# TensorE's order in a round of attention: the products with the values in one run of three groups and one of two

**Trace summary.** One profiled execution on the slowest core, in us unless ns is written; L12 is line 12 of the kernel. 1 busy time (PEld: TensorE's weight loads), 2 busy tenths in 40 slices (PEclk: granted clock), 3 DMA queues, 4 the chain that ended last, 5 costly groups with the idle time before them and its releaser, 6 DMA issues.

```text
span 320.4 us, 7016 instructions; the slowest of 8 cores (315.3 to 320.4 us)
## 1 busy us (share of the span) xinstructions
PE 281.2 (88%) x2240; PEld 195.4 (61%) x2240; DVE 179.8 (56%) x512; ACT 184.5 (58%) x581; POOL 122.7 (38%) x318
## 2 busy tenths in 40 slices
PE   0066789999999999999898889999999999999995
PEld 0034455566666666665455568688777787787673
DVE  4142656566677666667773452233566666665773
ACT  8015246566666677665565541326787786777771
POOL 3366242345555666645543375022033033033000
PEclk9999779999999999999999999999999999999997
DMA  3923554545554433334420000000000000000000
GB/s 97 239 78 84 124 107 95 122 117 126 129 128 88 85 76 74 75 73 92 84 47 4 0 0 8 0 0 3 1 2 12 0 13 10 3 11 12 0 13 24
DMA packets 28005, 18.10 MB, mean 56 GB/s; under 512 B 2912, under 2 KB 26336, under 8 KB 27968
## 3 DMA queue, kind: packets, MB, share of 16 engines
q1 hardware_dynamic: 27968, 17.64, 24.9%
HBM read 6.16 MB, written 0.66 MB: 21 GB/s over the span
## 4 chain that ended last, share of the span: by engine, by line
PE 61%; POOL 11%; DVE 9%; issue 7%; DMA 6%; SPq 3%; ACT 1%; POOLq 0%; DVEq 0%; ACTq 0%
PE bank L1426 5%; PE bank L1423 5%; PE bank L1439 4%; PE bank L695 4%; DMA X<-in_x 4%; PE bank L1025 3%; DVE negmax_a L565 3%; PE bank L722 3%; PE bank L1476 3%; PE bank L684 3%; PE bank L711 2%; PE bank L750 2%; PE bank L1398 2%; PE bank L1509 2%; PE bank L1397 2%
## 5 line engine op out<-in xcount | busy, mean ns | idle before, releaser
L565 DVE TENSOR_REDUCE negmax_a<-bank 128x4 f32<-128x512 f32 (+1 forms) x80 | 53.4, 670 | 27.5 <-PE bank L695 26.7
L498 ACT ACTIVATE pT_a<-bank 128x512 f32<-128x512 f32 (+1 forms) x80 | 47.8, 599 | 25.7 <-PE bank L711 25.7
L1211 ACT ACTIVATE p_l<-bank,negmax_l 128x116 f32<-128x116 f32 (+1 forms) x128 | 44.7, 355 | 7.7 <-DVE negmax_l L1277 6.6
L490 ACT ACTIVATE turned_a<-bank 128x512 fp32r<-128x512 f32 (+1 forms) x48 | 24.9, 529 | 33.0 <-PE bank L684 33.0
L1277 DVE TENSOR_REDUCE negmax_l<-bank 96x2 f32<-96x256 f32 (+1 forms) x64 | 26.2, 410 | 28.4 <-PE bank L1423 15.4
L695 PE MATMUL bank<-kB_a,turned_a 128*128 128x512 f32 x80 | 40.3, 510 | 1.1 <-DVE negmax_a L565 1.1
L722 PE MATMUL bank<-pT_a,vpad_a 128*32 128x128 f32 (+1 forms) x640 | 33.9, 285 | 0.2 <-DVE a_a L581 0.2
L711 PE MATMUL bank<-qB_a,turned_a 128*128 128x512 f32 (+1 forms) x80 | 29.6, 403 | 0.9 <-DMA qB_a<-mT_a 0.9
L722 PEld LDWEIGHTS bank<-pT_a,vpad_a 128*32 128x32 f32 (+1 forms) x640 | 12.7, 108 | 21.3 <-issue 16.6
L1211 ACT ACTIVATION_READ_ACCUMULATOR p_l<-bank,negmax_l 128x1 f32 (+1 forms) x128 | 25.1, 196 | 0.0
L1158 POOL COPY xpad_l<-X 128x160 f32<-128x160 f32 x8 | 2.6, 320 | 53.2 <-PE bank L1476 53.2
(11 more groups left out here) (181 smaller groups left out, 645.7 us busy)
## 6 DMA issues: line engine op xcount, KB each, us to landing
kB_a<-turned_a SPq DMA_DIRECT2D x64, 80.0 KB, 2.3
qB_a<-turned_a SPq DMA_DIRECT2D x64, 80.0 KB, 2.2
last_pack_sb<-in_last_pack SPq DMA_DIRECT2D x4, 340.0 KB, 3.9
ff_pack_sb<-in_ff_pack SPq DMA_DIRECT2D x4, 320.0 KB, 3.8
VEC<-in_vectors SPq DMA_DIRECT2D x1, 640.0 KB, 13.7
out<-yt_l SPq DMA_DIRECT2D x8, 80.0 KB, 1.6
qB_a<-mT_a SPq DMA_DIRECT2D x32, 10.0 KB
self_pack_sb<-in_self_pack SPq DMA_DIRECT2D x1, 480.0 KB, 7.5
```

The costliest lines, as they stand in the source:

```text
L490: act.activation(blocks.turned[:, j % T_BUFS, a:b, :], bank[:, 0:128 * (b - a)].rearrange("p (g n) -> p g n", n=N), ACT.Copy).then_inc(tur ...
L498: act.activation(pT[0:keys(j), n % RING, :], T[n % 2][0:keys(j), :], ACT.Exp, scale=scale).then_inc(p_ready, 1)
L565: dve.tensor_reduce(negmax[:, j % 2, 4 * g:4 * g + 4], src, AX.X, ALU.max, negate=True).then_inc(s_reduced, 1)
L1211: last = act.activation(p[0:rows, u, c, at:at + cols], S[c % 2][0:rows, at:at + cols], ACT.Exp, bias=negmax[0:rows, m:m + 1], accum_out=su ...
```

**Starting point.**

| | before |
|---|---|
| median of three runs | 321.35 us |
| the profiled execution | 322.12 us |
| its span on the slowest core (core 5) | 320.4 us |
| spans of the eight cores | 315.3 to 320.4 us |
| TensorE busy | 281.2 us (88%) |
| ScalarE / VectorE / GpSimd busy | 184.5 / 179.8 / 122.7 us |
| products with the values (line 722) | 640, 33.9 us busy |
| GpSimd waiting for means (line 123, VectorE), 40 to 190 us | 41.4 us |
| TensorE waiting for split maxima (line 702), 40 to 190 us | 5.2 us |

**Computes.**

```python
def _attn(x, ctx, wq, wk, wv, wo, bo, heads):
    ...
    sim = jnp.einsum('bhid,bhjd->bhij', q, k) * scale
    a = jax.nn.softmax(sim, axis=-1)
    out = jnp.einsum('bhij,bhjd->bhid', a, v)
    out = out.transpose(0, 2, 1, 3).reshape(b, n, heads * dh)
    return out @ wo + bo
...
h1 = _ln(x, n1_g, n1_b)
x = _attn(h1, h1, q1, k1, v1, o1_w, o1_b, heads) + x
h2 = _ln(x, n2_g, n2_b)
x = _attn(h2, context, q2, k2, v2, o2_w, o2_b, heads) + x
```

**Modification.** The five `weighted` groups stood one by one between other products: groups 0, 1, 2 and 3 in round i = j+1, group 4 in round j+2. Now groups 0, 1 and 2 run together in round j+1, ahead of the projection, and groups 3 and 4 together in round j+2. `turn_num` moves behind `scores` of group 0 and `scores_turned` of group 2, and the second and third parts of `turn_stack` come ahead of the run of three. No instruction is added or taken away, and the lists of the other engines are as they were.

```diff
             at(scores_turned, i - 1, 0)
             at(scores_turned, i - 1, 1)
+            at(weighted, i - 2, 3)
             at(weighted, i - 2, 4)
             midway(pe, i, 0)
             at(turn_stack, i + 3, 0)
             at(turn_max, i)
-            at(turn_num, i - 2)
             at(scores, i + 1, 0)
             at(scores_turned, i - 1, 2)
+            at(turn_num, i - 2)
             at(project_out, i - 3)
             if i >= 0:
                 at(turn_h, i + 4)
             midway(pe, i, 1)
-            at(weighted, i - 1, 0)
             at(scores, i + 1, 1)
             at(scores_turned, i - 1, 3)
             at(turn_stack, i + 3, 1)
+            at(turn_stack, i + 3, 2)
+            at(weighted, i - 1, 0)
             at(weighted, i - 1, 1)
-            at(turn_stack, i + 3, 2)
+            at(weighted, i - 1, 2)
             for j in projected(i):
                 if i < 0:
                     at(turn_h, j)
@@
             midway(pe, i, 2)
             at(scores, i + 1, 2)
             at(scores_turned, i - 1, 4)
-            at(weighted, i - 1, 2)
             at(turn_a, i - 2)
             at(scores, i + 1, 3)
-            at(weighted, i - 1, 3)
             at(scores, i + 1, 4)
             midway(pe, i, 3)
```

**Estimate beforehand.** The prediction took the rounds to be bound by a nearly full TensorE and a loop over VectorE and GpSimd. It summed 321.35 - 3.8 + 2.6 = 320.15 us, predicting 320.1 us, with 316.8 to 323.2 holding it 8 times in 10.

**After the run.** The kernel now needs 1.2% more time.

The changed kernel took 326.16 us (median of six runs, 324.04 to 347.48) against 321.4 us for six runs of the kernel before beside them. The ratio is 1.0121, with a 95% interval of 1.0073 to 1.0169: slower by about 3.9 us. Every ratio in this document leaves out the runs more than 1.5% above the fastest of their kernel (here 329.59 us, in which one core was late, and 347.48 us, in which the four cores of one die were slow at a lower clock), while the medians are of all runs. The profiled execution took 326.37 us, with a span of 324.7 us on its slowest core.

What follows compares the result with a forecast made beforehand.

Steps and rivals of the forecast that it cites:

- TensorE's saving: On TensorE, three borders of lone groups of weighted values go each round, shedding an estimated 0.4 to 0.6 us a round.
- The loop through VectorE and GpSimd: Rounds 4 to 10: later division lengthens the chain back to the turn of the maxima by about 0.37 us, +2.6 us.
- Nine other rounds: Rounds without weight splitting, four early and five late: allowing for new waits at last scores, 0.4 us each, -3.8 us.
- The tail: The end of the attention and everything behind it: claimed to keep their time.
- The other side: Later division stretches seven loops by 0.46 us, other rounds gain only 0.15: 323.2 us; slower by over 0.3% given 0.24.

**Why the prediction was wrong.**

It forecast 320.1 us, a small gain; the kernel became 1.21% slower, by about 3.9 us. The main cause is the later turn of the numerators, which VectorE's division waits for. Moved alone in the kernel before, it cost 0.92% (1.0062 to 1.0122), about 3.0 us, and put back in the changed kernel it brought the time from a ratio of 1.0121 to 1.0018 (0.9992 to 1.0045), no difference from before. The forecast had this cost in its sum. What failed is the gain that was to outweigh it. (Turn i below is the start of the turn of the maxima of attention i; times from turn to turn are medians of the eight cores.)

- **TensorE's saving, 0.4 to 0.6 us a round by fewer borders: right in size.** Five groups held TensorE's loads for 1.36 us a round instead of 1.80, and the gaps at three borders went too. The Trainium skill, page "TensorEngine Tiling (Array Packing)", section "Key Properties", states that changing the tiling mode drains TensorE. The trace agrees with a cost at each border, as a lone group holds its successor for 0.36 us and three in a run for 0.79, not 1.08; that the cost is such a drain no run here shows.
- **The loop through VectorE and GpSimd grows by 0.37 us in seven rounds, +2.6 us: right.** The step said that the division starts later by two products, with no idle time behind it on VectorE up to the statistics that GpSimd waits for. The loop went from 8.73 to 9.06 us where weights are split, and to 9.02 with the turn of the numerators alone moved; from turn 4 to turn 11 the change measured 2.35 us more.
- **Nine other rounds gain 0.4 us each, -3.8 us: this step failed** (nine times 0.4 is 3.6, a slip that matters little). Seven of these rounds lie between turn 1 and turn 15: from turn 1 to 3, from 3 to 4, from 11 to 12 and from 12 to 15 the change measured -0.34 + 0.39 + 0.01 + 0.90 = +0.96 us.
  - From turn 1 to 2, where there are no numerators to turn yet, the gain came: 8.63 us became 8.14. From turn 2 to 3 and from 11 to 12 it was there and the same move ate it. VectorE's copies of the turned input stand behind the division, so TensorE waited for them ahead of the run of three groups (2.4 us in ten waits). With the turn of the numerators put back, these two spacings were 0.35 and 0.41 us shorter than before, 0.4 us a round, as forecast. The forecast charged the later division to the loop alone, though every round has the same list on VectorE.
  - From turn 3 to 4 TensorE waited 0.5 to 0.9 us for the maxima that a DMA brings, which it did not before. With the turn of the numerators put back it waited 0.8 to 1.4 us there, and that spacing was 9.26 us against 8.77 before.
  - In the late rounds there was nothing to gain on the median core. In the first of them the DMA queue on SyncE issues ten transfers a round, 2.67 + 2.60 + 1.61 = 6.88 us of rounds that were 7.2 us long, and the maxima land 2.1 us after their issue; in the last, two landings of 2.1 to 2.2 us follow one another. TensorE, being quicker, only waited longer: up to 0.66 us before, 0.4 to 2.2 us with the change. That the queue sets these rounds is read from the traces; no run relieved it. The forecast rested on no row of these rounds.
- **The tail keeps its time: wrong.** From turn 15 to the end two cores took 157.4 and 157.5 us, where no core took more than 155.3 before. After the longer waits the granted clock fell to its lower level on six of eight cores, and from turn 12 to the end those six took 1.4 to 3.1 us longer than the median core before. With the old list from round 12 on, or with transposes filling the waits, no core's clock fell from 145 to 190 us, and the ratio was 1.0074 or, less surely, 1.0040. The kernel's time is that of its slowest core, so a fall on a few cores is enough.
- **The other side, named as 323.2 us,** had the later division right. The rest of it, last scores that wait for maxima, was not what took the gain in the other rounds: from turn 1 to 2, where the gain came, TensorE waited 0.3 us for them, and after that 0.1 us a round or less.

What stays open is why the clock fell on some cores and not on others. Two cores waited 1.61 and 1.71 us for the maxima and kept it, and it fell on three cores behind a wait of 1.26 us for VectorE that the kernel before has as well, at full clock. So the length of the wait alone does not decide it.

**What to carry to other kernels.**

When a short operation is moved behind others on the busiest engine, follow what it feeds on the next engine's fixed list: everything behind it there moves too, in every round that has the operation and not only where a chain shows it. Ask of each stage by itself what would bound it if TensorE were faster; where a DMA queue was already busy for nearly the whole round, a faster TensorE bought only a longer wait. And a longer wait can cost more than its length: here the clock fell behind it on most cores.

**What the runs showed of the hardware.**

- In the changed kernel the clock fell on six cores behind waits for a DMA of 1.5 to 2.2 us, in a stretch in which TensorE was otherwise busy for most of the time, and on three of them again behind a wait of 1.26 us; with the turn of the numerators put back, one core's clock fell 1.6 us after a wait of 1.20 us. A product of 512 columns then held its successor for 0.43 us instead of 0.23.
- It did not fall behind the waits of up to 0.66 us at the same places in the kernel before, nor behind that kernel's waits of 1.27 and 1.36 us for VectorE. With transposes of the identity in the waits the clock stayed at 1.00 on all cores from 145 to 190 us, though waits of up to 1.18 us were left.
- Issuing a transfer between two places in on-chip memory mostly kept the queue on SyncE busy for 0.6 to 0.8 us each, one after another; ten of them filled 6.9 us of a round.
